# Attention output projection in three passes of split values and weights, Gelu table load behind two chunk copies

**Profile.** The page is one execution under the profiler, slowest core; times in us unless marked ns, Lnnn a source line. Parts: engine busy times, 40 slices in busy tenths (PEclk is TensorE's granted clock), DMA queues, the critical chain, the costliest instruction groups (busy, mean ns, idle before and its releaser), DMA issues.

```text
span 3716.4 us, 81394 instructions
## 1 busy us (share of the span) xinstructions
PE 3427.4 (92%) x28256; PEld 2860.2 (77%) x28256; DVE 2657.0 (71%) x5175; ACT 2139.9 (58%) x6607; POOL 1176.3 (32%) x992
## 2 busy tenths in 40 slices
PE   3888887899999999999999999999999999999997
PEld 2667666688878888877888788888788887878886
DVE  6555556777777777777777777777677778777773
ACT  2555555555656565656565565656565656565653
POOL 6111113332333333333333333323333334433330
PEclk9999999999999999999999999999999999999999
DMA  4000000000010000000000100000000001000001
GB/s 105 4 4 3 6 20 24 30 1 0 0 39 28 9 1 0 23 28 24 1 0 0 40 28 9 1 0 29 22 24 1 0 0 39 28 9 0 0 0 46
DMA packets 45078, 58.26 MB, mean 16 GB/s; under 512 B 15633, under 2 KB 32013, under 8 KB 44697
## 3 DMA queue, kind: packets, MB, share of 16 engines
q1 hardware_dynamic: 43288, 50.78, 4.4%
q0 software_dynamic: 1536, 4.20, 0.4%
HBM read 50.77 MB, written 4.19 MB: 15 GB/s over the span
## 4 chain that ended last, share of the span: by engine, by line
PE 36%; issue 35%; POOL 11%; ACT 10%; DVE 8%; DMA 0%; POOLq 0%; ACTq 0%; DVEq 0%; SPq 0%
PE S L572 5%; POOL qr L1480 5%; ACT Pr L883 4%; POOL qr L1491 4%; PE A L453 3%; PE A L455 3%; PE A L454 3%; PE A L630 3%; PE S L504 2%; PE T L530 2%; DVE qr L1186 2%; PE T L473 2%; PE O L550 1%; DVE nm L1145 1%; DVE t L1190 1%
## 5 line engine op out<-in xcount | busy, mean ns | idle before, releaser
L1480 POOL TENSOR_TENSOR qr<-qr,t 128x512 f32<-128x512 f32 x448 | 576.8, 1287 | 1364.3 <-DVE t L1190 1364.3
L883 ACT ACTIVATE Pr<-S,nm 128x128 f32<-128x128 f32 x1792 | 634.8, 379 | 568.4 <-DVE nm L1145 518.2
L453 PE MATMUL A<-Wh,xsh 128*128 128x512 f32 x1344 | 577.6, 430 | 8.5 <-ACT V L827 5.3
L455 PE MATMUL A<-Wh,xsl 128*128 128x512 f32 x1344 | 533.8, 397 | 0.0
L454 PE MATMUL A<-Wl,xsh 128*128 128x512 f32 x1344 | 533.7, 397 | 0.0
L1491 POOL TENSOR_TENSOR qr<-qr,rn 128x512 f32<-128x512 f32 x384 | 389.4, 1046 | 235.5 <-DVE rn L1095 235.5
L1145 DVE TENSOR_REDUCE nm<-S 128x8 f32<-128x1024 f32 x224 | 273.3, 1220 | 212.0 <-PE S L504 212.0
L572 PE MATMUL S<-OT,Wo 128*128 128x256 f32 x1792 | 414.9, 379 | 3.0 <-DVE OT L1250 2.1
L897 ACT ACTIVATE PT<-T 128x512 f32<-128x512 f32 x480 | 262.1, 595 | 238.7 <-PE T L530 237.6
L1186 DVE TENSOR_TENSOR qr<-raw,tab 128x512 f32<-128x512 f32 x448 | 385.0, 859 | 13.1 <-ACT raw L833 12.6
L883 ACT ACTIVATION_READ_ACCUMULATOR Pr<-S,nm 128x1 f32 x1792 | 390.3, 218 | 0.0
(11 more groups left out here) (144 smaller groups left out, 7880.2 us busy)
## 6 DMA issues: line engine op xcount, KB each, us to landing
Wraw<-in_l_wqkv SPq DMA_DIRECT2D x72, 256.0 KB, 2.8
W1raw<-in_l_w SPq DMA_DIRECT2D x6, 1364.0 KB, 5.9
Wo<-in_l_wo SPq DMA_DIRECT2D x6, 1024.0 KB, 5.5
W<-in_l_w SPq DMA_DIRECT2D x6, 640.0 KB
kept<-hT SPq DMA_DIRECT2D x8, 256.0 KB, 2.5
qr<-kept SPq DMA_DIRECT2D x1, 2048.0 KB, 8.9
tab<-in_tab_l SPq DMA_DIRECT2D x6, 256.0 KB, 3.3
Wraw<-in_wq SPq DMA_DIRECT2D x4, 256.0 KB, 5.9
```

Source lines behind the costliest of these rows:

```text
L453: mm(ps[:, :], xsh[:, k, toks], Wh[:, k, kind, cols], start=(k == 0 and b.q.kind == "L"), stop=False)
L455: last = mm(ps[:, :], xsl[:, k, toks], Wh[:, k, kind, cols], start=False, stop=(k == KD - 1))
L883: last = f(Pr[:, u % 2, e, a, t, :], S[:, e, a * SEQ + t * P:a * SEQ + (t + 1) * P], ACT.Exp, bias=nm[:, u % 2, i:i + 1], accum_out=rs[:, ...
L1480: p.tensor_tensor(chunk(slot), chunk(slot), t2[:, slot % 2, :], ALU.add).then_inc(g_add, 1)
```

**Old kernel.**

| | before |
|---|---|
| median of three runs | 3717.45 us (3715.19 to 3717.49) |
| the profiled execution's own time | 3718.3 us |
| its span | 3716.4 us |
| granted TensorE clock, mean | 0.98 |
| TensorE matmul busy | 3427.4 us, 92% |
| TensorE weight load busy | 2860.2 us, 77% |
| VectorE busy | 2657.0 us, 71% |
| ScalarE busy | 2139.9 us, 58% |
| GpSimd busy | 1176.3 us, 32% |

**Reference program.**

```python
def layernorm(x, eps=1e-05):
    m = jnp.mean(x, -1, keepdims=True); v = jnp.var(x, -1, keepdims=True)
    return (x - m) / jnp.sqrt(v + eps)

# h: 8 sequences of 256 tokens, 256 wide; 16 heads of 64
h = jnp.take(weight * ((mask_u < 0.9) / 0.9), ids, axis=0)

def global_attention(x):                    # one layer, causal, rotary, scale 1/8
    q, k, v = (einsum('bsd,hdk->bshk', x, W) + b for W, b in ((W_Q, b_Q), (W_K, b_K), (W_V, b_V)))
    q, k = apply_rotary(q), apply_rotary(k)
    z = einsum('bhqk,bkhd->bqhd', softmax(where(causal, einsum('bqhd,bkhd->bhqk', q, k) / 8, -inf)), v)
    return einsum('bqhd,hdm->bqm', z, W_O) + b_O          # output projection

def attn_layer(x, Wqkv, qs, ksc, Wo):       # local, window 64, look back one window
    q, k, v = split(x @ Wqkv, 3, -1)
    q, k = rotary(l2norm(q) * qs), rotary(l2norm(k) * ksc)
    out = local_attention(q, k, v)
    return out @ Wo                                       # output projection, (256 x 1024) @ (1024 x 256)

def ffn_layer(x, g, bln, W1, b1, W2, b2):
    a, gate = split((layernorm(x) * g + bln) @ W1 + b1, 2, -1)
    return a * gelu(gate) @ W2 + b2

h = h + global_attention(layernorm(h))
x = layernorm(h)
for i in range(6):
    x = attn_layer(shift_tokens(x), Wqkv[i], q_scale[i], k_scale[i], Wo[i]) + x
    x = ffn_layer(shift_tokens(x), ln_g[i], ln_b[i], W1[i], b1[i], W2[i], b2[i]) + x
return h + x
```

**Change tried.** The output projection is computed from operands in f32r. `Wo` is cut once a layer into `Woh` (ScalarE) and `Wol` (GpSimd). Each unit's output is copied from `O` to `OTh` by ScalarE, and VectorE, which copied it before, subtracts `OTh` from `O` into `OTl`. TensorE then makes three passes for each product: `Woh` with `OTh`, `Woh` with `OTl`, `Wol` with `OTh`. The load of the Gelu table moves from in front of the copies of chunks 3 and 4 to behind them, behind the copy of the turned queries and behind the first output copy. On VectorE `evac_o` moves behind `scale_p` and `evac_k`. To make room, buffers that only the global steps use (`PrX`, `PTX`, `qz`, `bias`) share memory with others, and `qz` is zeroed later, by VectorE. The core of the diff, with the engine of each part named in a comment line:

```diff
         Wl = sb("Wl", [P, KD, 3, INNER], f32r)
-        Wo = sb("Wo", [P, PAIRS, DIM])
+        Woh = sb("Woh", [P, PAIRS, DIM], f32r)
+        with ExitStack() as raw_weights:
+            Wo = raw_weights.enter_context(nc.sbuf_tensor("Wo", [P, PAIRS, DIM], f32))
+        Wol = sb("Wol", [P, PAIRS, DIM], f32r)
...
+        with ExitStack() as global_only:
+            PrX = global_only.enter_context(nc.sbuf_tensor("PrX", [P, 2, 2, 2, P], f32))
+            PTX = global_only.enter_context(nc.sbuf_tensor("PTX", [P, 2, 2, P], f32))
+            qz = global_only.enter_context(nc.sbuf_tensor("qz", [P, 2, 2, P], f32))
...
-        OT = sb("OT", [P, PAIRS, SEQ])
+        OTh = sb("OTh", [P, PAIRS, SEQ], f32r)
+        OTl = sb("OTl", [P, PAIRS, SEQ], f32r)
...
     # TensorE, out_project
-                    pe.wait_ge(w_o, 16 * (layer + 1))
+                    pe.wait_ge(g_wol, 2 * (layer + 1))
...
                     for m in range(KD):
-                        last = mm(ps[:, m * SEQ:(m + 1) * SEQ], Wo[:, a, m * P:(m + 1) * P], OT[:, a, :],
-                                  start=(a == 0 and m == 0), stop=(a == PAIRS - 1), skip_group_check=True)
+                        to, cols = ps[:, m * SEQ:(m + 1) * SEQ], slice(m * P, (m + 1) * P)
+                        mm(to, Woh[:, a, cols], OTh[:, a, :], start=(a == 0 and m == 0), stop=False,
+                           skip_group_check=True)
+                        mm(to, Woh[:, a, cols], OTl[:, a, :], start=False, stop=False, skip_group_check=True)
+                        last = mm(to, Wol[:, a, cols], OTh[:, a, :], start=False, stop=(a == PAIRS - 1),
+                                  skip_group_check=True)
...
     # ScalarE
+            def evac_o(b, u):
+                n = UNITS * b.n_a + u
+                act.wait_ge(pe_o, n + 1)
+                act.wait_ge(pe_wo, b.n_a)
+                f(OTh[:, 2 * u:2 * u + 2, :], O[:, :].rearrange("p (a q) -> p a q", a=2), ACT.Copy).then_inc(a_ot, 1)
+            def cut_wo(b):
+                layer = 0 if b.a.kind == "G" else b.a.layer + 1
+                act.wait_ge(w_o, 16 * (layer + 1))
+                for x in (slice(0, PAIRS // 2), slice(PAIRS // 2, PAIRS)):
+                    f(Woh[:, x, :], Wo[:, x, :], ACT.Copy).then_inc(a_woh, 1)
...
     # ScalarE, local_step
                     evac_p(b, 0)
                     exps(b, 1)
-                if ffn:
-                    warm_table(b, 0, ACT.Gelu)
                 if b.q:
                     evac_chunk(b, 3)
                     evac_chunk(b, 4)
                 if b.a:
                     evac_q(b, 2)
+                    evac_o(b, 0)
+                    if isinstance(b.a.seq, int) and b.a.seq == 0:
+                        cut_wo(b)
                 if start and b.a:
                     cut_qkv(*later[1])
                 if ffn:
+                    warm_table(b, 0, ACT.Gelu)
                     gelus(b, 0)
                     gelus(b, 1)
                     gelus(b, 2)
...
                     evac_q(b, 3)
+                    evac_o(b, 1)
...
                     exps(b, 3)
+                    evac_o(b, 2)
...
                     evac_p(b, 3)
+                    evac_o(b, 3)
...
     # VectorE
             def evac_o(b, u):
                 n = UNITS * b.n_a + u
-                dve.wait_ge(pe_o, n + 1)
-                dve.wait_ge(pe_wo, b.n_a)
-                v.tensor_copy(OT[:, 2 * u:2 * u + 2, :], O[:, :].rearrange("p (a q) -> p a q", a=2)).then_inc(v_ot, 1)
+                dve.wait_ge(a_ot, n + 1)
+                v.tensor_tensor(OTl[:, 2 * u:2 * u + 2, :], O[:, :].rearrange("p (a q) -> p a q", a=2),
+                                OTh[:, 2 * u:2 * u + 2, :].bitcast(f32), ALU.subtract).then_inc(v_ot, 1)
...
     # VectorE, local_step
-                    evac_o(b, 0)
                     scale_p(b, 1)
                     evac_k(b, 2)
+                    evac_o(b, 0)
...
                     maxima(b, 2)
-                    evac_o(b, 1)
                 if ffn:
                     hidden(b, 3)
                 if b.a:
                     scale_p(b, 2)
                     evac_k(b, 3)
+                    evac_o(b, 1)
...
-                if b.a:
-                    evac_o(b, 2)
                 if ffn:
                     hidden(b, 5)
                 if b.a:
                     scale_p(b, 3)
+                    evac_o(b, 2)
...
     # GpSimd
+            def cut_wo(b):
+                layer = 0 if b.a.kind == "G" else b.a.layer + 1
+                for i, x in enumerate((slice(0, PAIRS // 2), slice(PAIRS // 2, PAIRS))):
+                    pool.wait_ge(a_woh, 2 * layer + i + 1)
+                    p.tensor_tensor(Wol[:, x, :], Wo[:, x, :], Woh[:, x, :].bitcast(f32), ALU.subtract).then_inc(g_wol, 1)
...
                     scale_qk(b, (0, 1, 2, 3))
+                if b.a and isinstance(b.a.seq, int) and b.a.seq == 0:
+                    cut_wo(b)
```

More of the change, by code:

```diff
@@ L143, in tower_kernel @@
         bO = sb("bO", [P, KD])
-        bias = sb("bias", [P, HALF], f32r)
         pick = sb("pick", [P, 6], f32r)
@@ L167, in tower_kernel @@
         kT = sb("kT", [P, 2, 2, SEQ])
-        qz = sb("qz", [P, 2, 2, P])
-        Pr = sb("Pr", [P, 2, 2, 2, 3, P])
+        Pr = sb("Pr", [P, 2, 2, 2, TT, P])
         nm = sb("nm", [P, 2, 8])
@@ L174, in tower_kernel @@
         rr = sb("rr", [P, 2, 8])
-        PT = sb("PT", [P, 2, 2, 3, P])
+        PT = sb("PT", [P, 2, 2, TT, P])
         Vm = sb("Vm", [P, INNER])
-        OT = sb("OT", [P, PAIRS, SEQ])
+        OTh = sb("OTh", [P, PAIRS, SEQ], f32r)
+        OTl = sb("OTl", [P, PAIRS, SEQ], f32r)
         xf = sb("xf", [P, KD, SEQ])
@@ L185, in tower_kernel @@
         bG = sb("bG", [P, MT])
+        with ExitStack() as global_only:
+            bias = global_only.enter_context(nc.sbuf_tensor("bias", [P, HALF], f32r))
         xnh = sb("xnh", [P, KD, SEQ], f32r)
@@ L191, in tower_kernel @@
         emb = [V[:, e, 0:TT * DIM].rearrange("p (t c) -> p t c", c=DIM) for e in range(2)]
-        cen = [xf, OT[:, 0:KD, :]]
+        cen = [xf, t2[:, 0, :].rearrange("p (k q) -> p k q", k=KD)]
         esum = sb("esum", [P, 2, TT])
@@ L201, in tower_kernel @@
         yb = [xf, V[:, 1, 0:KD * SEQ].rearrange("p (k q) -> p k q", k=KD)]
-        yo = [sqF, OT[:, 0:KD, :]]
+        yo = [sqF, t2[:, 1, :].rearrange("p (k q) -> p k q", k=KD)]
         S = ctx.enter_context(nc.psum_tensor("S", [P, 3, 512], f32))
@@ L222, in tower_kernel @@
         w_o, w_1, w_2, w_tab = sem("w_o"), sem("w_1"), sem("w_2"), sem("w_tab")
-        zeroed, tail_zeroed = sem("zeroed"), sem("tail_zeroed")
+        zeroed, tail_zeroed, qz_zeroed = sem("zeroed"), sem("tail_zeroed"), sem("qz_zeroed")
         pe_e, pe_n, pe_y = sem("pe_e"), sem("pe_n"), sem("pe_y")
@@ L232, in tower_kernel @@
         a_xs, a_warm = sem("a_xs"), sem("a_warm")
+        a_woh, a_ot = sem("a_woh"), sem("a_ot")
         a_wh, a_w1h = sem("a_wh"), sem("a_w1h")
@@ L244, in tower_kernel @@
         g_wl, g_w1l = sem("g_wl"), sem("g_w1l")
-        g_root = sem("g_root")
+        g_root, g_wol = sem("g_root"), sem("g_wol")
         g_add, g_rot = sem("g_add"), sem("g_rot")
@@ L528, in turn_p @@
                         at = (2 * e + x) * P
-                        of = Pr[:, u % 2, e, i, x, :] if i < 2 else Pr[:, u % 2, e, x, 2, :]
+                        of = Pr[:, u % 2, e, i, x, :] if i < 2 else PrX[:, u % 2, e, x, :]
                         last = nc.tensor.transpose(ps[:, at:at + P], of, idf[:, :])
@@ L551, in values @@
                         if b.a.kind == "G":
-                            mm(to[:, P:SEQ], V[:, 0, cols], p[:, 2, :], start=True, stop=False)
+                            mm(to[:, P:SEQ], V[:, 0, cols], PTX[:, a, e, :], start=True, stop=False)
                             last = mm(to[:, P:SEQ], V[:, 1, cols], p[:, 1, :], start=False, stop=True)
@@ L768, in _ @@
             pe.wait_ge(s_const, N_CONST)
-            pe.wait_ge(zeroed, 6)
+            pe.wait_ge(zeroed, 5)
             def turn_norm(s, e):
@@ L886, in exps @@
                             x = 8 + 2 * e + a
-                            last = f(Pr[:, u % 2, e, a, 2, :], S[:, 2, e * SEQ + a * P:e * SEQ + (a + 1) * P], ACT.Exp,
+                            last = f(PrX[:, u % 2, e, a, :], S[:, 2, e * SEQ + a * P:e * SEQ + (a + 1) * P], ACT.Exp,
                                      bias=nm[:, u % 2, i:i + 1], accum_out=rs[:, u % 2, x:x + 1])
@@ L895, in evac_p @@
                     act.wait_ge(pe_o, UNITS * b.n_a + u)
-                    to = PT[:, i, :, 0:2, :] if i < 2 else PT[:, :, :, 2, :].rearrange("p a e k -> p e a k")
+                    to = PT[:, i, :, :, :] if i < 2 else PTX[:, :, :, :].rearrange("p a e k -> p e a k")
                     f(to, T[i % 2][:, :].rearrange("p (e x k) -> p e x k", e=2, x=2), ACT.Copy).then_inc(a_pt, 1)
@@ L1063, in _ @@
             act.wait_ge(pe_n, SEQS)
+            act.wait_ge(qz_zeroed, 1)
             keep_norm(SEQS - 1)
@@ L1167, in scale_p @@
```

(10 more changed lines are left out.)

**After the run.** New time over old: 0.9832, so faster.

The kernel after the change takes 3654.74 us (median of four runs, 3652.24 to 3656.51), against 3717.47 us in the same session: 62.7 us less, a ratio of 0.9832 with a 95% interval of 0.9815 to 0.9849. The profiled execution has a span of 3651.7 us.

A forecast was written before the change was run, and what follows sets the result against it. TensorE was taken to set the pace, busy in nearly all of the span. The sum was 3717 - 71 (passes) - 13 (load's move) + 8 (cuts, copies, waits) = 3641 us; predicted 3640 us, between 3600 and 3668 us.

The forecast's parts named there:

- The passes: 0.079 us for each of 896 products, 71 us.: Output projection on TensorE: three split passes take 0.353 us a product against 0.432 us, in 56 steps of 16 products.
- The load's move, with the new copy in the same chain: 0.27 us a step: ScalarE's chain: load moved, not removed; new copy adds about 0.5 us, 0.27 us idle disappears, value product starts 0.27 us earlier.
- The slack of 0.5 us: Between ScalarE's probability copies ending at 2010.42 us and the value product starting at 2010.92 us.
- 13 us for the load's move in all.: TensorE's value product starts 0.27 us earlier in 48 steps; most of the 80.0 us wait was not expected back.
- 8 us for cuts, global steps and new short waits.: Loss set against the gains: each layer's weight cuts, output copies in 8 global steps, short TensorE waits; estimated without a row.
- The other output copies fall where ScalarE idles.: ScalarE: output copies other than those already counted in its chain and the global steps fall in its idle time.
- The two other ways it could have gone.: Handover copies on TensorE's path, giving 3760 us, or the whole chunk-copy wait coming back, giving 3574 us.
- A copy's 0.53 us on TensorE's path at each of 224 handovers, 119 us: Strongest opposing case: output goes through ScalarE then VectorE, time 3760 us; slower had chance 0.04.
- the whole wait of 80 us: Opposite case: TensorE's wait for the chunk copy behind the table load all comes back, time 3574 us; no chance of its own.
- the chances of 0.93 for faster and 0.03 for the same: Odds for the whole kernel's measured time: faster 0.93, same 0.03, slower 0.04.

**Why the prediction was right, and which of its terms were not.**

The change made the kernel 63 us faster, 3654.7 us against 3717.5 us; 3640 us was forecast, within 3600 to 3668 us. Three effects make up the 63 us, and kernels that have some of them and not the others give each a size. The three cheaper passes give 71 us: with the full-precision product put back and the rest kept the kernel takes 3726.2 us. Moving the load of the Gelu table gives 52 us: alone on the old kernel it makes 3665.3 us, and taken out of the new one it costs 57 us (3711.7 us). Splitting the operands costs 61 us: that is the distance from 3665.3 to 3726.2 us, two kernels that differ by the output copies on ScalarE, the weight cuts, their waits, the order of VectorE's list and the shared room. 71 + 52 - 61 = 62 us. Without the table load's move the three passes would have brought 5 us, 3711.7 against 3716.9 us.

In what follows a typical step is one of the 46 steps with feed-forward that is away from a layer's start and ran at full clock. The chunk copy is ScalarE's copy of a part of the QKV projection out of PSUM, for which TensorE waited 80 us in all. The probability copies are ScalarE's copies of the turned probabilities, which the second value product of a step needs.

- *The passes: 0.079 us for each of 896 products, 71 us.* Right, and measured as 71.4 us. What carried it was to take the cost of a pass from the distance between starts (0.216 us before; 0.1175 us, at the same shape, in the feed-forward) and not from the length of the records, 0.38 and 0.28 us. The projection came out at 0.119 us a pass.

- *The load's move, with the new copy in the same chain: 0.27 us a step, because ScalarE's work from the chunk copies to the probability copies stays nearly as long as before, and the value product has 0.5 us of slack.* Right for a typical step: 1.51 us gained at the chunk copy, 1.24 us lost at the second value product, 0.27 us net. Two loads of 1.28 us, the copy, the Gelus and the probability copies follow each other without a gap. The slack of 0.5 us behind this chain and the 0.27 us of idle time that stood in it before are all that moving something within the chain can give; moved alone on the old kernel, without the new copy, the load gave 0.76 us a typical step. With the two loads taken out the wait at the second value product vanished, and the kernel took 3638.3 us. That 0.27 us was met so closely is in part luck. The chain grew as forecast, by 0.25 us where 0.23 us stood (2001.43 to 2010.42 us before, 1971.48 to 1980.72 us after). But it began 0.16 us earlier in the step, 0.72 and not 0.88 us behind the first up product (1970.76 and 2000.55 us), and the value product started 0.15 us behind the chain's end (1980.87 us), where the forecast had nothing. These two cancel.

- *13 us for the load's move in all.* Too small, and this is the first step that missed. It left out the clock. A wait of 1.7 us for the chunk copy was in some steps followed by about 3.4 us at 1.2 GHz, and such a step took 1.53 us longer (63.45 against 61.92 us). The local layers ran 78.5 us at half clock before and 17.1 us after; with the load put back it was 102.4 us. What the move gave beyond the typical steps was 17 us on the old kernel (52 us less 46 x 0.76) and 34 us in the new one (57 us less 46 x 0.50), about 5 of which are not the clock's. The Trainium skill ("TensorE: Matmul & The Clock Gate", section "HAM oscillation — how this bites in real kernels") puts the price of half clock at half the time spent in it; an estimate by that rule is 1.7 us for a stretch of 3.4 us, and the traces come near it with 1.53 us on the old kernel and 1.30 us on the new one with the load put back.

- *8 us for cuts, global steps and new short waits.* Far too small, and the second miss. Of the 61 us of splitting, 22 us are the first unit's output copy, which stands in ScalarE's chain and which the 0.27 us had already counted; 39 us remain. 17 us of them lie in front of the first step with feed-forward and ate the passes' gain there: that step begins at 714.9 us, 2.7 us later than before. 6.4 of the 17 us are in the first local step, where the weights are cut; with the weights cut only once, in the global layer, that step is 5.2 us shorter. The rest of the 39 us is at the layers' starts. There TensorE waits 2.5 us for the last unit's low part in one step of five layers, and each cut delays the chain and the work of VectorE beside it. Cutting the weights only once gave 7.5 us back in all. How the remainder divides between these waits, and what costs 10 us in the global layer, stays open.

- *The other output copies fall where ScalarE idles.* Right in a typical step, whose part from the second value product to the projection stayed at 16.1 us; not shown for the global steps.

- *The two other ways it could have gone.* A copy's 0.53 us on TensorE's path at each of 224 handovers, 119 us, did not come: in a typical step only the first unit's copy lies on it, and with its high part copied by VectorE such a step was 0.50 us shorter. Nor did the whole wait of 80 us come back: the move gave 0.27 us of the 1.5 us in a typical step.

The time was met within 15 us because two misses partly cancel. On the old kernel the move's part that nobody counted is 17 us, and the splitting cost 39 us where 8 us stood: 3641 - 17 + 31 = 3655 us. That is luck. The typical step was forecast to 0.03 us (1.53 us, and 1.50 us came), with the two small errors above that cancel as well; the steps that are not typical decided the rest. The gain is 1.7%, clear of the noise but less than 2%; a reader who calls a kernel faster only from 2% on would call the two the same, and against that the chances of 0.93 for faster and 0.03 for the same were too sure.

**What to carry to other kernels.**

Follow an instruction that you move to the end of its engine's gapless chain: the wait that it removes at its old place comes back there, less the slack that the chain's last consumer had and the idle time inside the chain. Look at the granted clock behind every repeated wait of TensorE before pricing it, since a wait of 1.7 us here could cost nearly that much again. And price a split of operands by its copies as well as by its passes: here the passes gave 71 us and the copies and cuts took 61, and having VectorE make one of the copies in place of ScalarE won 16 us more.

**What the runs showed of the hardware.**

A wait of 1.7 us was followed by half clock in some steps and not in others that look the same in the timeline: 46 steps of the kernel before had the wait, and the clock fell behind it in 15 of them. In the kernel after with the table load put back it fell behind 20 of 46 such waits. With that wait at 0.2 us and one of 1.2 us in front of the second value product it fell behind none of them; the 4 stretches in the local layers stand at layers' starts.

A table load took 1.283 us in each of the 97 cases of the trace after the change. The Trainium skill ("ScalarE: Activation LUTs", section "What ACT_TABLE_LOAD costs") gives the same 1283 ns and counts a drain of about 1380 ns with each switch. The measured timeline decides: the load at 1974.58 us is followed by the warming activation at 1975.87 and by the Gelu at 1975.98 us, and the copy ahead of it, which started 0.71 us earlier, took 0.69 us: the timeline has no room for a drain, and a switch cost 1.40 us with the warming.

Two operations of VectorE took much longer while GpSimd cut a weight. VectorE's timeline after the change, the first row in a step without such a cut beside it:

```profile
1971.90 1.29 DVE L1208 TENSOR_TENSOR Pr<-Pr,rr 128x512 f32<-128x512 f32 x2
...
2057.18 3.39 DVE L1208 TENSOR_TENSOR Pr<-Pr,rr 128x512 f32<-128x512 f32 x2
```

GpSimd's timeline at the second of them:

```profile
2057.02 2.40 POOL L1538 TENSOR_TENSOR Wl<-Wraw,Wh 128x1024 fp32r<-128x1024 f32 x1
```

The same work took 3.39 us and not 1.29 us, and the 2.1 us between them are nearly the cut's length. Two operations beside the cut of `Wo` for the first local layer took 5.36 us. Cuts of QKV weights were there before the change too, and the new cuts of `Wo` add to it: of the 448 such operations, 0.69 us long as a rule, 5 took more than 2.5 us before the change and 17 after it. With the weights of `Wo` cut only once it was 10. The group's rows of the two pages, before and after, have its busy time in us and the mean of one in ns:

```profile
L1169 DVE TENSOR_TENSOR Pr<-Pr,rr 128x512 f32<-128x512 f32 x448 | 312.3, 738 | 7.7
L1208 DVE TENSOR_TENSOR Pr<-Pr,rr 128x512 f32<-128x512 f32 x448 | 337.6, 795 | 7.7
```

That the two engines hinder each other is read from the timelines and was not tried by itself.
